# Score matmuls over 48 or 51 rows instead of 128, with no zero fills of the stacked buffers

**Profile.** One profiled execution on the slowest core, in us unless ns is written; L12 is line 12 of the kernel. 1 busy time (PEld: TensorE's weight loads), 2 busy tenths in 40 slices (PEclk: granted clock), 3 DMA queues, 4 the chain that ended last, 5 costly groups with the idle time before them and its releaser, 6 DMA issues. The chain is left out here.

```text
span 455.6 us, 6561 instructions; the slowest of 8 cores (439.3 to 455.6 us)
## 1 busy us (share of the span) xinstructions
PE 372.0 (82%) x2458; PEld 200.4 (44%) x2458; DVE 226.5 (50%) x622; ACT 153.3 (34%) x315; POOL 97.5 (21%) x173
## 2 busy tenths in 40 slices
PE   3485997159989999994688889789899379999995
PEld 2332564136565433362465333224555124456773
DVE  5825752037637234553485923346666056616433
ACT  6231773101253412161022511023343006664650
POOL 7445654001012300203012500010333012121001
PEclk9768898758998999999699858857688768888999
DMA  7173009856000000007530910000002700000000
GB/s 202 20 88 36 6 4 99 235 58 198 1 0 2 0 0 0 0 5 80 58 110 6 325 67 1 0 1 0 0 1 34 66 5 4 4 2 0 1 1 12
DMA packets 12149, 19.72 MB, mean 43 GB/s; under 512 B 1806, under 2 KB 10046, under 8 KB 11605
## 3 DMA queue, kind: packets, MB, share of 16 engines
q1 hardware_dynamic: 9331, 6.42, 11.2%
q0 software_dynamic: 2496, 12.81, 11.0%
q10 hardware_dynamic: 290, 0.07, 0.1%
HBM read 13.18 MB, written 0.13 MB: 29 GB/s over the span
## 5 line engine op out<-in xcount | busy, mean ns | idle before, releaser
L528 PE MATMUL PS<-CB 128*128 128x512 bf16 x230 | 68.1, 433 | 15.3 <-DMA QK_A<-PARTS 10.7
L516 POOL TENSOR_TENSOR small<-small 128x2 f32<-128x2 f32 (+1 forms) x22 | 15.3, 702 | 157.1 <-DVE small L493 83.1
L970 ACT ACTIVATE PR<-PS 128x512 f32<-128x512 f32 x64 | 37.6, 595 | 28.9 <-PE PS L956 19.6
L528 PEld LDWEIGHTS PS<-CB 128*128 128x128 bf16 x230 | 24.4, 107 | 46.1 <-issue 33.8
L1448 DVE TENSOR_TENSOR PR<-PR,PS 128x512 f32<-128x512 f32 x23 | 15.7, 688 | 42.2 <-PE PS L1377 42.2
L897 DVE TENSOR_REDUCE MX<-PS 128x1 f32<-128x512 f32 x32 | 21.5, 690 | 25.7 <-PE PS L874 25.7
L1102 PE MATMUL PS<-QK_S 128*128 128x128 bf16 x128 | 14.6, 254 | 23.3 <-DMA QK_S<-PARTS 22.7
L1182 DVE TENSOR_TENSOR PR<-PS,CF 128x512 f32<-128x512 f32 x32 | 21.1, 684 | 16.1 <-PE PS L1102 16.1
L890 DVE CUSTOM_DVE_ANT_0 MASKED<-PS,CB 128x256 bf16<-128x256 f32 (+1 forms) x64 | 21.1, 387 | 15.9 <-PE PS L870 11.6
L1412 ACT ACTIVATE PR<-PS 128x512 f32<-128x512 f32 x23 | 13.7, 598 | 40.8 <-PE PS L1368 40.7
L1102 PEld LDWEIGHTS PS<-QK_S 128*128 128x128 bf16 x128 | 9.1, 111 | 30.8 <-issue 29.1
(11 more groups left out here) (292 smaller groups left out, 751.5 us busy)
## 6 DMA issues: line engine op xcount, KB each, us to landing
QK_S<-in_inL POOLq DMA_DIRECT2D x1, 2176.0 KB, 10.2
EARLY<-in_downL POOLq DMA_DIRECT2D x1, 2176.0 KB, 15.6
QK_S<-PARTS SPq DMA_DIRECT2D x16, 128.0 KB
EARLY<-in_inL POOLq DMA_DIRECT2D x1, 1792.0 KB, 16.8
into_L<-in_inL POOLq DMA_DIRECT2D x1, 1152.0 KB, 7.7
QK_A<-BIG SPq DMA_DIRECT2D x8, 128.0 KB
QK_S<-PARTS POOLq DMA_DIRECT2D x8, 128.0 KB, 8.2
wall_L<-in_wL SPq DMA_DIRECT2D x1, 905.5 KB, 9.4
```

Source lines behind the costliest of these rows:

```text
L528: pe.matmul(bank(b), cb("ident"), cb("mask_k"), start=True, stop=True, skip_group_check=True)
L970: act.activation(PR[:, n % 8, :], bank(3 + n % 2), ACT.Exp, scale=SCALE).then_inc(S(a + ".exp"), 1)
```

**Old kernel.**

| what | number |
|---|---|
| time, median of 2 | 459.52 us (459.02 to 460.03) |
| the profiled execution's own time | 457.39 us |
| its span, slowest core (core 2) | 455.6 us |
| spans of the eight cores | 439.3 to 455.6 us |
| PE busy | 372.0 us (82%) |
| DVE, ACT, POOL busy | 226.5, 153.3, 97.5 us |
| ScalarE's fill of QK_A | from 3.40 us, 3.62 us |
| GpSimd's fill of QK_A | from 7.92 us, 3.51 us |
| stacked rows moved to QK_A by DMA, layer 3 | 3% of the chain that ended last |

**Reference program.**

```python
# layer 0: sliding-window softmax attention (a) and causal linear attention (s), 16 heads of width 8
scores = jnp.einsum('bhnre,bhnse->bhnrs', qb, kc) / np.float32(np.sqrt(E))
attn = jax.nn.softmax(jnp.where(mask, scores, -1e30), axis=-1)
A = jnp.einsum('bhce,bhde->bhcd', qi, ki) * tril
# layer 1: linear attention again (l). layer 3: full softmax attention (f)
logits = jnp.einsum('bhqd,bhkd->bhqk', q, k) * scale
attn = jax.nn.softmax(logits, axis=-1)
# layer 2, between them: a gated scan, then a spiking feed-forward part, no scores
```

**Change tried.** The score matmuls of all four attention parts read 48 partitions, or 51 where the rows of the maximum are read too. Those three rows, and the ones, move from partition 96 to partition 48, right behind the stack. The five fills, their semaphores and the waits for them are gone, the column of zeros that ScalarE's fill read among them. The number of matmuls and their columns are the same.

```diff
--- before.py
+++ after.py
@@ -46,7 +46,9 @@
-M_ROW = 96
+STACKED = E * len(Q_PARTS)
+M_ROW = STACKED
+SHIFTED = M_ROW + 3
@@ -291,8 +293,8 @@
         ONCE = {n: ctx.enter_context(nc.semaphore(n)) for n in
-                ["x_in", "own_in", "ident_in", "cf_in", "cb_in", "rows_in", "ones_in", "column_zero", "half_ready",
-                 "v_ready", "zero_a", "zero_s", "wall_L0_first", "out_done"]
+                ["x_in", "own_in", "ident_in", "cf_in", "cb_in", "rows_in", "ones_in", "half_ready",
+                 "v_ready", "wall_L0_first", "out_done"]
                 + ["wall_" + n for n in ("L0", "L1", "L2", "L3")]
                 + ["experts_" + n for n in MOE]}
         phase = {}
@@ -392,11 +394,6 @@
             return all_parts(a)[:, 3 * which + i, :]
-        def words(a, which):
-
-            return QK[a][:, :, :, :].rearrange("p h i t -> p (h i t)").bitcast(F32).rearrange(
-                "p (h i t) -> p h i t", h=H, i=2)[:, :, which, :]
-
         def w(layer, name, a=0, b=None):
             o, n, r = at[layer][name]
             return WALL[layer][0:r, o + a:o + (n if b is None else b)]
@@ -813,9 +810,6 @@
         def stack(eng, a, hf, groups):
             c = half(hf)
-            if a in ("a", "s") and hf == 0:
-
-                eng.wait_ge(S("zero_" + a), 2)
             for g in groups:
                 q, k = Q_PARTS[g], K_PARTS[g]
                 for part in sorted({q, k} if a != "f" or hf else {k}):
@@ -867,11 +861,12 @@
                 lo = 1 if t == 0 else 0
                 for j in range(2):
                     h = first + 2 * u + j
-                    last = pe.matmul(PS[:, b, 256 * j + 128 * lo:256 * (j + 1)], QS[a][:, h, tile(t)],
-                                     KS[a][:, h, P * (t - 1 + lo):P * (t + 1)], start=True, stop=True,
+                    last = pe.matmul(PS[:, b, 256 * j + 128 * lo:256 * (j + 1)], QS[a][0:STACKED, h, tile(t)],
+                                     KS[a][0:STACKED, h, P * (t - 1 + lo):P * (t + 1)], start=True, stop=True,
                                      skip_group_check=True)
             else:
-                last = pe.matmul(bank(b), QS[a][:, first + u, query_tile(a, t)], KS[a][:, first + u, :],
+                last = pe.matmul(bank(b), QS[a][0:STACKED, first + u, query_tile(a, t)],
+                                 KS[a][0:STACKED, first + u, :],
                                  start=True, stop=True)
             last.then_inc(S(a + ".s1"), 1)
@@ -954,12 +949,12 @@
                     h = first + 2 * u + j
                     for c in range(1 if t == 0 else 0, 2):
                         last = pe.matmul(PS[:, b, 256 * j + 128 * c:256 * j + 128 * (c + 1)],
-                                         KS[a][:, h, tile(t - 1 + c)], QS[a][:, h, tile(t)],
+                                         KS[a][0:SHIFTED, h, tile(t - 1 + c)], QS[a][0:SHIFTED, h, tile(t)],
                                          start=False, stop=True, skip_group_check=True)
             else:
                 for j in range(4):
-                    last = pe.matmul(PS[:, b, tile(j)], KS[a][:, first + j, tile(u)],
-                                     QS[a][:, first + j, query_tile(a, t)],
+                    last = pe.matmul(PS[:, b, tile(j)], KS[a][0:SHIFTED, first + j, tile(u)],
+                                     QS[a][0:SHIFTED, first + j, query_tile(a, t)],
                                      start=True, stop=True, skip_group_check=True)
             last.then_inc(S(a + ".s2"), 1)
@@ -1021,9 +1016,6 @@
             pe.wait_ge(S(a + ".p0"), both(a, 1))
             keep_warm(pe, a + ".s1", 7)
             wait_stacked(pe, a, 0)
-            if a == "f":
-
-                pe.wait_ge(S("f.m_zero"), 1)
             if a == "a":
                 pe.wait_ge(S("s.relu"), both("s", 1))
@@ -1099,8 +1091,8 @@
                 pe.wait_ge(S("a.sum"), HALVES)
             for j in range(4):
                 h = 4 * g + j
-                last = pe.matmul(PS[:, PRODUCTS[i % 3], tile(j)], KS[a][:, h, tile(n)],
-                                 QS[a][:, h, tile(n)], start=True, stop=True)
+                last = pe.matmul(PS[:, PRODUCTS[i % 3], tile(j)], KS[a][0:STACKED, h, tile(n)],
+                                 QS[a][0:STACKED, h, tile(n)], start=True, stop=True)
             last.then_inc(S(a + ".s"), 1)
         def tensor_linear_start(pe, a):
@@ -1747,7 +1739,6 @@
             sp.dma_start(CB[:, :], T["cb"]).then_inc(S("cb_in"), 16)
             sp.dma_start(CF[:, CF_FIRST:], T["cf"][:, CF_FIRST:]).then_inc(S("cf_in"), 16)
             sp.dma_start(WALL["L0"][:, WALL_FIRST:], T["wL0"][:, WALL_FIRST:]).then_inc(S("wall_L0"), 16)
-            sp.wait_ge(S("zero_a"), 2)
             sp.dma_start(KS["a"][M_ROW:M_ROW + 3, :, :], T["ones_rows"].rearrange("p (h t) -> p h t", h=H)
                          ).then_inc(S("ones_in"), 16)
             for hf in range(HALVES):
@@ -1773,7 +1764,6 @@
             def bring_wall(m):
                 g.dma_start(WALL[m][:, :], T["w" + m]).then_inc(S("wall_" + m), 16)
-            g.memset(small[:, 6, :], 0.0).then_inc(S("column_zero"), 1)
             g.memset(small[:, 7, :], -0.5).then_inc(S("half_ready"), 1)
             g.wait_ge(S("half_ready"), 1)
             def set_values(values_in, n):
@@ -1785,8 +1775,6 @@
             set_values(V_A, 0)
             gpsimd_norm(g, "n0")
-            g.memset(words("a", 0), 0.0).then_inc(S("zero_a"), 1)
-            g.memset(words("s", 1), 0.0).then_inc(S("zero_s"), 1)
             for hf in range(HALVES):
                 stack(g, "a", hf, BY_GPSIMD)
             set_values(V_S, 2)
@@ -1824,10 +1812,6 @@
             act.dma_start(CF[:, 0:CF_FIRST], T["cf"][:, 0:CF_FIRST]).then_inc(S("ident_in"), 16)
             act.dma_start(ROWS[:, :], T["rows"]).then_inc(S("rows_in"), 16)
             act.dma_start(OWN_IN[:, :], T["own"]).then_inc(S("own_in"), 16)
-            act.wait_ge(S("column_zero"), 1)
-
-            act.activation(words("a", 1), small[:, 6, 0:1].unsqueeze(2).to_broadcast([P, H, L // 2]), ACT.Copy
-                           ).then_inc(S("zero_a"), 1)
             act.wait_ge(S("half_ready"), 1)
             act.wait_ge(S("wall_L0_first"), 16)
@@ -1872,7 +1856,6 @@
             v.wait_ge(S("x_in"), 16)
             vector_norm(v, "n0", link)
-            v.memset(words("s", 0), 0.0).then_inc(S("zero_s"), 1)
             vector_qk(v, "a", link)
             v.wait_ge(S("wall_L0"), 16)
@@ -1981,10 +1964,6 @@
             gpsimd_norm(g, "n2")
             gpsimd_norm(g, "n2f")
-
-            g.wait_ge(S("norm_rstd"), RSTD_AT["n3"])
-            g.memset(words("a", 0)[M_ROW:, :, :], 0.0).then_inc(S("f.m_zero"), 1)
-            g.wait_ge(S("f.m_zero"), 1)
             g.wait_ge(S("wall_L3"), 16)
             g.tensor_tensor(b1g[:, :], w("L3", "b1"), w("L3", "gate"), ALU.mult).then_inc(S("L3.b1g"), 1)
```

**Forecast.** The start was taken as bound by a chain (VectorE normalizing, ScalarE and VectorE splitting, DMA stacking, then scores), not by TensorE. Gains of 9 + 3 = 12 us turn 459.5 into about 447.5 us, range 441 to 453.

**Outcome.** Change in run time: +9.6%.

The kernel after the change takes 507.0 us (median of 13 runs, 503.81 to 524.75); the kernel before took 460.57 us beside it (median of 10, 459.02 to 462.91). The ratio is 1.0958, with a 95% interval of 1.0915 to 1.1000: slower by 9.6%.

A forecast was written before the change was run, and what follows sets the result against it.

The forecast's parts named there:

- The matmuls keep their number and their columns, so I give fewer rows no gain and no loss: Score matmuls of all attention parts: reading fewer rows was given no gain and no loss, since matmul number and columns stay.
- The strongest way to the other side: Score stages: fewer active rows lower TensorE's clock; some 100 us a fifth slower, 20 us lost, about 467 us; slower 0.04.
- where 1.8 was forecast: Start: VectorE's six normalizing operations, 8.17 us while GpSimd fills, should take about 1.8 us when nothing is filled.
- the forecast of 9 us for the start: Start: VectorE's own fill 3.5 plus normalizing 6.4 gives 9.9 us, counted as 9; stacking transfers and scores move forward whole.
- The prediction's other way to lose: Start: transfers could meet the loads of weights and give back 3 us or so; no separate chance given.
- ScalarE's fill: Start: this fill ends before ScalarE's first work, so removing it was called worth nothing.
- The fill ahead of layer 3: Ahead of layer 3: two operations in the chain of waits take 3.68 us beside the fill instead of 0.60; 3.1 us gained.
- the two fill terms: Fills at the start and ahead of layer 3: 9 + 3 = 12 us gained by removing them.

**Why the prediction was wrong.**

The main cause: with score matmuls that read 48 or 51 rows the granted TensorE clock in their stages falls (on core 0 to between 0.50 and 0.72, from 0.83 to 0.95), and other products there slow down with them (the value products in layer 3's stage from 285 to 420 ns on average). With the narrow rows alone and all fills kept, the kernel took 513.86 us, 1.1163 times the kernel before (1.1126 to 1.1200). With all 128 rows read and the fills out of the chains it took 449.27 us against 458.91, faster by 2.1% by these medians. The kernel with both changes took 507.0 us, 1.0958 times (1.0915 to 1.1000).

**"The matmuls keep their number and their columns, so I give fewer rows no gain and no loss": this is the step that failed.** On core 0 the four score stages took 61.5, 31.5, 55.0 and 27.1 us before (175.1 together) and 81.0, 45.5, 66.9 and 43.5 us after (236.9): 61.8 us more, with the clock down from 0.83, 0.95, 0.91 and 0.92 to 0.60, 0.62, 0.72 and 0.50. The whole kernel lost less, 46 us, because the slowest core of the kernel before had a lower clock in its last 200 us without any change to the rows (0.77 in the attention of layer 3, against 0.92 on core 0). The quickest score product of a linear attention took 213 ns with 48 rows and 219 with 128, while the median went from 219 to 311. So at its quickest the narrow product took about the time of the full one, and the stage still lost: that time does not say what clock the stage will get.

**What the clock follows.** The busy share does not explain it. In the first softmax stage TensorE was busy for 41.2 of 61.5 us at a clock of 0.83 with 128 rows, and for 71.3 of 77.9 us at 0.53 with 48 rows and the fills kept. TensorE was busier and the clock lower. Part of the longer busy time is the low clock itself (the median score matmul of the stage took 417 ns instead of 273), but two kernels that differ only in the rows read, 48 (51) and 96, took 513.86 and 458.34 us, with a clock of 0.50 and 0.90 in layer 3's stage on core 0, so the clock depends on the rows. And it is local: with 48 rows in the two linear attentions alone the kernel took 479.58 us beside 462.73, and on core 0 the clock fell in those two stages alone (to 0.79 and 0.72, from 0.95 and 0.91; the softmax stages had 0.83 and 0.91). It is not in proportion to the rows: 64 rows took 517.62 us and 96 rows 458.34, beside 458.91 of the kernel before. With 65 rows it took 491 and 495 us: the first softmax stage was nearly as long as with 64 rows (74 to 76 us against 78 to 81), the linear stages as short as with 96. Where between 64 and 96 rows the loss ends, whether the number of rows counts or only whether more than 64 are read, and on which side of the product, stays open. The rows of zeros change no score; all that the runs show of them is a clock of 0.90 in layer 3's stage with 96 rows read, against 0.50 with 64.

**The strongest way to the other side was right in kind, and wrong in size and chance.** The prediction named a fall of the clock in the score stages because fewer rows are active. At that time it was a supposition, since the trace of the kernel before only shows a clock that is uneven between stages (0.83 to 1.00 on core 0). The runs show it for the rows read: with them as the only change, the clock of the four stages went from 0.83, 0.95, 0.91 and 0.92 to 0.53, 0.82, 0.72 and 0.50 on core 0. It was put as a fifth on some 100 us, both the author's estimates, or 20 us lost, 467 us in all, and the chance of slower as 0.04. The stages that carry scores are 175 us long, since value products, gathers and projections stand between the scores, and products that are no scores slowed as well (in stage s on core 0, on average, the value products from 285 to 411 ns and the gathers from 304 to 393). The stages grew by 35% (236.9 / 175.1), or 61.8 us.

**The fills cost what VectorE's rows said, and the start gave back less.** The six normalizing operations beside GpSimd's fills went from 8.17 to 1.62 us, where 1.8 was forecast. The same operation took up to 7.08 us beside a fill, and 0.347 at most once no fill was left. But the forecast of 9 us for the start was too large: scores began at 29.27 instead of 32.77 us, 3.5 us earlier. The prediction let the parts, the stacking transfers and the scores move forward whole. They did not. The first split parts came 7.8 us earlier (12.30 instead of 20.11 us), the last only 4.8 us (18.22 instead of 23.02). The reason is TensorE: its projections for the two attentions of layer 0, in four groups, took some 4 us each (they start at 9.49, 13.63, 17.64 and 21.64 us), and with the fills two groups and a part of the third were done by 14.7 us, while VectorE was still held up; TensorE then waited 6.1 us for it. The last group ended at 25.9 instead of 27.2 us. So 1.3 of the 3.5 us came from TensorE's chain and 2.2 us from its wait for the stacked rows, which was gone; the rest was hidden. This is the term of the sum that was mis-sized, 9 for 3.5. The prediction's other way to lose, transfers at the start that meet each other, shows as well: two of SyncE's stacking issues took 3.0 and 2.8 us, and none over 1.9 with the fills; what held them up was not tested.

**ScalarE's fill was not free to remove.** Its first operation had hidden a table load of 1.28 us at 2.11 us. The prediction called this fill worth nothing. Without it the load stands at 7.49 us in the chain, and ScalarE's first operation on data started 2.07 us behind TensorE's first transposes (6.72 to 8.79) instead of 0.78 (6.91 to 7.69 in the kernel before), a loss of 1.3 us.

**The fill ahead of layer 3 was right.** Two operations took 0.60 us instead of 3.68: the 3.1 us that were forecast. Layer 2 became 6.1 us shorter on core 0. With the same fill it took 62.8 us in the run with 96 rows (clock 0.85) and 66.3 in the kernel before (0.83), so up to 3.5 us of the 6.1 can be variation between runs.

With the clock left alone, that is with all 128 rows read and the fills out of the way, the kernel took 449.27 us against 458.91: 9.6 us less, where the two fill terms had given 12. On core 0 the start gave 4.1 us and layer 2 gave 7.5, some of it such variation (10.7 us in all, 439.3 to 428.6). That 449.27 lies near the forecast 447.5 is in part luck: a start term that was too large, and more from layer 2 than was forecast.

**What to carry to other kernels.**

Here a matmul's cost had two parts, its own time and what its rows did to the clock of the work near it. With the rows cut to what the sum needs, a score product at its quickest stayed as it was (213 against 219 ns), and the clock of its stages fell to between 0.50 and 0.72, which made them 61.8 us longer on core 0. Where a kernel reads rows of zeros at a matmul's side, try the narrow read by itself before building on it, and compare the granted clock by stage. A fill is best put where its engine waits for input, and GpSimd's not beside VectorE's work on data: the six normalizing operations took 8.17 us beside GpSimd's fills and 1.63 us with the fills moved. With the fills moved to VectorE, ahead of its input, and to ScalarE, the start took 28.4 us, no longer than the 28.9 us without any fill, though VectorE's first step on data began 0.8 us later than in the kernel before (5.04 against 4.25 us).

**What the runs showed of the hardware that was not expected.**

- The granted clock in the score stages went with the rows read: in layer 3's, on core 0, 0.50 with 48 or 64 rows, 0.90 with 96 and 0.92 with 128. With 65 rows it was 0.72 to 0.77 on five cores and 0.56 on three.
- Some cores show a lower clock from layer 1's feed-forward part on, with all rows read too: on core 2 of the kernel before, with 128 rows, the matmuls of 512 columns in layer 3 took 437 ns at a clock of 0.77, against 389 ns at 0.92 on core 0. With 96 rows core 2 took 437 ns as well, and with 65 rows core 0. What holds them there isn't known.
- In the first 30 us the column of the granted clock can't be taken at its word: it reads 1.00 for core 0 of both kernels, while two matmuls of one row by 256 columns took 1.22 us there, against 0.69 for the same pair on core 2 of the kernel before at 10.4 us. Nor always later: with narrow rows alone it reads 0.91 for the first softmax stage of core 7 and 0.53 for core 0, while the median score matmul took 417 ns on both.
- Without ScalarE's first operation, the fill, its table load of 1.28 us stood in the chain, at 7.49 us instead of 2.11.
